# Waits of a per-sample matrix multiply chained from engine to engine, and the waits for its stores put behind the block

**Trace summary.** How to read it: one execution, slowest core, us unless ns; L and a number is a source line. 1 busy time by engine, 2 the same in 40 slices (tenths; PEclk the granted TensorE clock), 3 DMA queues, 4 the chain that set the end, 5 groups by cost and what they waited for, 6 DMA issues and landing times.

```text
span 322.8 us, 3365 instructions
## 1 busy us (share of the span) xinstructions
PE 243.8 (76%) x1088; PEld 110.6 (34%) x1088; DVE 160.5 (50%) x131; ACT 133.8 (41%) x132; POOL 55.1 (17%) x140
## 2 busy tenths in 40 slices
PE   3489999999978766888966687868798666878300
PEld 3334444444643322334322233323343222333100
DVE  0417677676674535452646643555536356435500
ACT  1015565566663424443534432434624244324300
POOL 5041222221221111110101111111101011100000
PEclk9879999999999998997999997989979999979855
DMA  7999999999999999999999999999999999999994
GB/s 289 425 420 420 404 429 424 426 428 425 427 428 426 428 427 428 429 425 429 427 427 427 428 427 426 429 426 427 428 426 428 428 426 427 428 426 428 427 428 208
DMA packets 17558, 134.80 MB, mean 418 GB/s; under 512 B 1041, under 2 KB 1042, under 8 KB 1170
## 3 DMA queue, kind: packets, MB, share of 16 engines
q1 hardware_dynamic: 8848, 67.64, 49.9%
q10 hardware_dynamic: 8706, 67.11, 49.2%
HBM read 67.63 MB, written 67.11 MB: 417 GB/s over the span
## 4 chain that ended last, share of the span: by engine, by line
DMA 60%; PE 27%; issue 2%; DVE 2%; POOL 1%; DVEq 1%; POOLq 0%; ACTq 0%; SPq 0%
DMA out<-ring 39%; PE products L170 25%; DMA ring<-x 21%; PE products L149 2%; DVE ring L198 1%; POOL pick L108 1%; DVEq L41 1%; DVE table L186 1%; POOL selected L133 0%; POOLq L128 0%; POOL ones L101 0%; DVE pick L182 0%; DVEq L193 0%; SPq L96 0%; ACTq L222 0%
## 5 line engine op out<-in xcount | busy, mean ns | idle before, releaser
L170 PE MATMUL products<-ring,selected 64*128 64x512 f32 x1024 | 237.2, 617 | 52.5 <-DMA ring<-x 46.6
L198 DVE COPY ring<-products 64x1024 f32<-64x1024 f32 x128 | 156.4, 1222 | 132.1 <-PE products L170 130.1
L214 ACT COPY ring<-products 64x1024 f32<-64x1024 f32 x128 | 128.7, 1006 | 163.3 <-PE products L170 161.6
L170 PEld LDWEIGHTS products<-ring,selected 64*128 64x128 f32 x1024 | 105.1, 195 | 184.3 <-issue 115.3
L133 POOL COPY selected<-table 64x256 f32 x128 | 50.7, 396 | 226.5 <-PE products L170 197.7
L149 PE MATMUL products<-loaded,pick 32*128 32x256 f32 x64 | 6.5, 588 | 4.9 <-DVE pick L182 4.9
L214 ACT ACT_TABLE_LOAD x4 | 5.1, 1283 | 6.0 <-DVE ring L198 2.9
L149 PEld LDWEIGHTS products<-loaded,pick 32*128 32x128 f32 x64 | 5.5, 310 | 5.5 <-POOL pick L108 4.8
L186 DVE TENSOR_TENSOR table<-products,unit 128x1024 f32<-128x1024 f32 x2 | 3.7, 1928 | 6.8 <-PE products L149 6.8
L108 POOL TENSOR_SCALAR_AFFINE_SELECT pick<-ones 32x512 f32<-32x512 f32 x4 | 2.6, 658 | 0.3
L182 DVE COPY pick<-pick 128x512 f32<-128x512 f32 x1 | 0.4, 426 | 4.3 <-POOL pick L108 4.3
## 6 DMA issues: line engine op xcount, KB each, us to landing
ring<-x SPq DMA_DIRECT2D x32, 2048.0 KB, 23.1
out<-ring ACTq DMA_DIRECT2D x32, 2048.0 KB, 43.7
loaded<-weights SPq DMA_DIRECT2D x1, 512.0 KB, 3.6
subject_row<-subjects ACTq DMA_DIRECT2D x1, 0.5 KB
```

What stands on the lines that cost most here:

```text
L170: last = nc.tensor.matmul(products[:, b, g, n * BANK:(n + 1) * BANK], selected[part, k, e * mixed:(e + 1) * mixed], ring[part, s, e * time ...
L198: nc.vector.tensor_copy(ring[0:HALF, s, b * times:(b + 1) * times], products[b * HALF:(b + 1) * HALF, s % PSUM_BUFS, 0, :]).then_inc(even_ ...
L214: nc.scalar.copy(ring[HALF:channels, s, b * times:(b + 1) * times], products[b * HALF:(b + 1) * HALF, s % PSUM_BUFS, 1, :]).then_inc(odd_d ...
```

**Timings so far.**

| what | value |
|---|---|
| time, median of 3 runs (lowest, highest) | 323.73 us (323.39, 324.32) |
| time of the profiled execution | 324.45 us |
| span of the profile | 322.8 us |
| TensorE matmuls (PE) | 243.8 us busy, 76% |
| VectorE (DVE) | 160.5 us, 50% |
| ScalarE (ACT) | 133.8 us, 41% |
| GpSimd (POOL) | 55.1 us, 17% |
| mean granted TensorE clock | 0.929 of full speed |
| DMA, 134.80 MB | mean 418 GB/s |
| TensorE matmuls idle before them for x | 46.6 us in 21 waits |
| chain of waits that ended last | DMA 60%, PE 27% |

**Computes.**

```python
# x: (128, 128, 1024) float32, subjects: (128,) int32 in 0..7, weights: (8, 128, 128) float32
w = weights[subjects]
x = x + jnp.einsum('bct,bcd->bdt', x, w)
```

**Modification.** Three things change. GpSimd's selection for the second sample of a span's first tile waits for that span's x, VectorE's last copy of a tile waits for the selections of the tile two further on, and ScalarE's last copy of a span waits for VectorE's copies. TensorE keeps only its waits for the two copies. Before the loop VectorE waits for the first two tiles' selections, and only then releases the PSUM buffers to TensorE; GpSimd's wait for the buffer moves ahead of the register load. The block is closed by a `with`, and ScalarE's waits for the stores stand behind it.

```diff
-        block = ctx.enter_context(nc.Block())
+        with nc.Block() as block:
@@ gpsimd, in the loop over tiles @@
+                        pool.wait_ge(product_ready[(s - SELECT_BUFS) % TILES_PER_TURN], turn + 1)
                         for g in range(2):
                             part = slice(g * HALF, (g + 1) * HALF)
                             subject = pool.value_load(...)
-                        if g == 0:
-                            pool.wait_ge(product_ready[(s - SELECT_BUFS) % TILES_PER_TURN], turn + 1)
+                            if g == 1 and s % SPAN == 0:
+                                pool.wait_ge(x_loaded[s // SPAN], turn * DMA + DMA)
                             nc.gpsimd.tensor_copy(selected[part, k:k + 1, :],
                                                   table[part, bass.ds(subject, 1), :]).then_inc(weights_selected[s], 1)
@@ gpsimd, behind the loop @@
+                for s in range(PSUM_BUFS):
+                    pool.sem_inc(weights_selected[s], 2)
@@ tensor, in the loop over tiles @@
-                    if s % SPAN == 0:
-                        pe.wait_ge(x_loaded[s // SPAN], turn * DMA + DMA)
-                    pe.wait_ge(weights_selected[s], 2 * turn + 2)
@@ vector @@
-            for s in range(TILES_PER_TURN - PSUM_BUFS, TILES_PER_TURN):
-                dve.sem_inc(even_drained[s], 2)
@@ vector, ahead of the loop @@
+                for s in range(PSUM_BUFS):
+                    dve.wait_ge(weights_selected[s], 2)
+                    dve.sem_inc(even_drained[s - PSUM_BUFS], 2)
@@ vector, in the loop @@
                         for b in range(2):
+                            if b == 1:
+                                dve.wait_ge(weights_selected[(s + PSUM_BUFS) % TILES_PER_TURN],
+                                            2 * turn + 2 + 2 * ahead(s, PSUM_BUFS))
                             nc.vector.tensor_copy(ring[0:HALF, ...], products[...]).then_inc(even_drained[s], 1)
@@ scalar, in the loop @@
                         for b in range(2):
+                            if b == 1 and s % SPAN == SPAN - 1:
+                                act.wait_ge(even_drained[s], 2 * turn + 2 + 2 * ahead(s, PSUM_BUFS))
                             nc.scalar.copy(ring[HALF:channels, ...], products[...]).then_inc(odd_drained[s], 1)
                         if s % SPAN == SPAN - 1:
                             act.wait_ge(odd_drained[s], 2 * turn + 2 + 2 * ahead(s, PSUM_BUFS))
-                        act.wait_ge(even_drained[s], 2 * turn + 2 + 2 * ahead(s, PSUM_BUFS))
...
-            for s in range(0, TILES_PER_TURN, SPAN):
-                act.wait_ge(stored[s // SPAN], turns * DMA)
+        for s in range(0, TILES_PER_TURN, SPAN):
+            nc.scalar.wait_ge(stored[s // SPAN], turns * DMA)
```

More of the change, by code:

```diff
@@ L81, in ahead @@
             return int(s >= TILES_PER_TURN - buffers)
-        block = ctx.enter_context(nc.Block())
-        @block.sync
-        def _(sp):
-            sp.dma_start(loaded[:], weights.rearrange("n (h l) d -> (n h) (l d)", l=SIDE)).then_inc(weights_loaded, DMA)
-            for s in range(0, TILES_PER_TURN, SPAN):
-                sp.dma_start(ring[:, s:s + SPAN], x_rows[:, s:s + SPAN, :]).then_inc(x_loaded[s // SPAN], DMA)
-            with sp.Fori(0, turns - 1) as turn:
-                for s in range(0, TILES_PER_TURN, SPAN):
[L93 to L129, removed]
-                        if g == 0:
-                            pool.wait_ge(product_ready[(s - SELECT_BUFS) % TILES_PER_TURN], turn + 1)
-                        nc.gpsimd.tensor_copy(selected[part, k:k + 1, :],
-                                              table[part, bass.ds(subject, 1), :]).then_inc(weights_selected[s], 1)
@@ L177, in _ @@
-        @block.vector
-        def _(dve):
-            for s in range(TILES_PER_TURN - PSUM_BUFS, TILES_PER_TURN):
-                dve.sem_inc(even_drained[s], 2)
[L181 to L219, removed]
-                        act.wait_ge(even_drained[s], 2 * turn + 2 + 2 * ahead(s, PSUM_BUFS))
[L221 to L224, removed]
-                act.wait_ge(stored[s // SPAN], turns * DMA)
@@ new lines, in subject_mix_kernel, with _ @@
+        with nc.Block() as block:
+            @block.sync
+            def _(sp):
+                sp.dma_start(loaded[:], weights.rearrange("n (h l) d -> (n h) (l d)", l=SIDE)).then_inc(weights_loaded, DMA)
+                for s in range(0, TILES_PER_TURN, SPAN):
+                    sp.dma_start(ring[:, s:s + SPAN], x_rows[:, s:s + SPAN, :]).then_inc(x_loaded[s // SPAN], DMA)
+                with sp.Fori(0, turns - 1) as turn:
+                    for s in range(0, TILES_PER_TURN, SPAN):
+                        tile = turn * TILES_PER_TURN + s
+                        sp.wait_ge(stored[s // SPAN], turn * DMA + DMA)
+                        sp.dma_start(ring[:, s:s + SPAN], x_rows[:, bass.ds(tile + TILES_PER_TURN, SPAN), :]
+                                     ).then_inc(x_loaded[s // SPAN], DMA)
+            @block.gpsimd
+            def _(pool):
+                nc.gpsimd.memset(ones[:], 1.0).then_inc(ones_ready, 1)
+                pool.wait_ge(ones_ready, 1)
+                for j in range(quarters):
+                    part = slice(j * QUARTER, (j + 1) * QUARTER)
+                    if j:
+                        pool.wait_ge(pick_ready, j)
+                    nc.gpsimd.affine_select(pick[part, :, :, 0, :], ones[part, :], [[1, pairs], [-HALF, 2], [-1, HALF]],
+                                            ALU.is_equal, 0.0, base=0, channel_multiplier=4).then_inc(pick_ready, 1)
+                pool.wait_ge(pick_ready, quarters)
+                for g in range(2):
+                    part = slice(g * HALF, (g + 1) * HALF)
+                    if g:
+                        pool.wait_ge(unit_ready, g)
+                    nc.gpsimd.affine_select(unit[part, :], ones[part, :wide], [[1, 2], [-1, mixed]],
+                                            ALU.is_equal, 0.0, base=0, channel_multiplier=2).then_inc(unit_ready, 1)
+                pool.wait_ge(subjects_loaded, DMA)
+                pool.wait_ge(table_ready, 2)
+                with pool.Fori(0, turns) as turn:
+                    for s in range(TILES_PER_TURN):
+                        k = s % SELECT_BUFS
+                        tile = turn * TILES_PER_TURN + s
+                        pool.wait_ge(product_ready[(s - SELECT_BUFS) % TILES_PER_TURN], turn + 1)
+                        for g in range(2):
+                            part = slice(g * HALF, (g + 1) * HALF)
+                            subject = pool.value_load(subject_row[0:1, bass.ds(2 * tile + g, 1)]).with_bounds(
+                                min_val=0, max_val=n_subjects - 1)
+                            if g == 1 and s % SPAN == 0:
+                                pool.wait_ge(x_loaded[s // SPAN], turn * DMA + DMA)
+                            nc.gpsimd.tensor_copy(selected[part, k:k + 1, :],
+                                                  table[part, bass.ds(subject, 1), :]).then_inc(weights_selected[s], 1)
+                for s in range(PSUM_BUFS):
+                    pool.sem_inc(weights_selected[s], 2)
+            @block.tensor
+            def _(pe):
+                for s in range(TILES_PER_TURN - SELECT_BUFS, TILES_PER_TURN):
+                    pe.sem_inc(product_ready[s], 1)
+                pe.wait_ge(pick_ready, quarters)
+                pe.wait_ge(pick_doubled, 1)
+                pe.wait_ge(weights_loaded, DMA)
+                for n in range(2):
+                    for r in range(pairs):
+                        for j in range(quarters):
+                            part = slice(j * QUARTER, (j + 1) * QUARTER)
+                            at = j * BANK + n * wide
+                            last = nc.tensor.matmul(
+                                weights_by_pair[:, at:at + wide],
+                                pick[part, r, n].rearrange("p g q -> p (g q)"),
+                                loaded[part, r * wide:(r + 1) * wide],
+                                start=(r == 0), stop=(r == pairs - 1))
+                last.then_inc(weights_spread, 1)
+                with pe.Fori(0, turns) as turn:
+                    for s in range(TILES_PER_TURN):
+                        k, b = s % SELECT_BUFS, s % PSUM_BUFS
+                        last_user = (s - PSUM_BUFS) % TILES_PER_TURN
+                        for n in range(banks):
+                            for e in range(2):
+                                for g in range(2):
+                                    part = slice(g * HALF, (g + 1) * HALF)
+                                    if n == 0 and e == 0:
+                                        pe.wait_ge((even_drained, odd_drained)[g][last_user], 2 * turn + 2)
+                                    last = nc.tensor.matmul(
+                                        products[:, b, g, n * BANK:(n + 1) * BANK],
```

(50 more changed lines are left out.)

**Effect.** The kernel needs nearly the same time, 0.29% less.

The changed kernel took 323.22 us (median of 11 runs, 322.55 to 323.60). Eleven runs of the kernel before had a median of 324.21 us (323.39 to 324.67). The ratio is 0.9971, 95% interval 0.9961 to 0.9980, which is 0.94 us less (324.21 x 0.0029), from 0.65 to 1.26. It is a small gain, but clear of noise. The gain is taken from this ratio, here and in the experiments, and not from the two medians, which differ by 0.99 us here.

What follows compares the result with a forecast made beforehand. The prediction took the DMA to bound the kernel, 134.8 MB at 427 GB/s in 316 us. The loop's moved waits counted nothing and the block's end saved 0.4: 323.7 - 0.4 = 323.3 us, range 322.3 to 324.4.

Steps and rivals of the forecast that it cites:

- No change within 0.3%: Whole kernel: time stays within 0.3% of before, chance 0.68, against 0.22 for faster and 0.10 for slower.
- The DMA bounds the kernel: Loads and stores: 134.8 MB at 427 GB/s are 316 us, and TensorE waits for the DMA.
- none of the moved waits in the loop lies on the path that sets the end: Loop: the change takes waits from TensorE and hangs them on other engines, none of it on the path setting the end.
- Selection and last copy come before the first matmul: After a load lands: 1.7 to 2 us with handoffs, plus 7.14 us of matmuls, 9.1 us, still under 9.9.
- A store goes out 15 us after its load: Stores in the loop: issued near 15 us after their load, not 9.9; more than four queued, so DMA engines stay fed.
- The last store: End of the loop: issued at 303.90 before, it comes 2 us later and still joins a queue.
- The block's end: After the last bytes: the closing handshake runs while stores drain, worth 0.2 to 0.6 of 0.8 us.
- The way to slower: Loop: 9.1 us chain plus lowered clock passes 9.9 us, stores bunch, DMA empty 2 to 3 us: 326 us; slower 0.10.

**Why the prediction was right, and which term was too small.**

The main cause first. Most of the gain of 0.94 us (0.65 to 1.26) comes from the end of the kernel: the block's closing handshake, in which the engines wait for each other, ran after the last store had landed, and can now run while the stores are still under way. With only ScalarE's waits for the stores moved behind the block the kernel was 0.87 us faster (0.58 to 1.20; 0.65 by the means of the runs). It has two parts: in the profiles 0.90 us from the last DMA packet to the close of the span became 0.45 us, and the mean device time beyond the span fell from 1.69 to 1.36 us. Together 0.78 us. The waits chained from engine to engine in the loop brought 0.42 us (0.13 to 0.75) when they were the only change, and the cause of that is open.

- *No change within 0.3% as the likeliest case, 323.3 us forecast.* The time was 323.22 us and the ratio 0.9971, a gain of 0.29%, at the very edge of that case. The absolute time was met partly because two offsets cancelled: the kernel before stood at 324.21 us in eleven runs where three had given 323.73, and the gain was 0.94 us where 0.4 was forecast.
- *The DMA bounds the kernel and none of the moved waits in the loop lies on the path that sets the end.* The first half held: the stretch from 44 to 316 us moved at 428 GB/s before and after. The second half held only roughly. It put the chained waits at nothing, and alone they made the kernel 0.42 us faster (0.13 to 0.75), little beside the waits they shift in every span, but as much as the whole forecast gain.
- *Selection and last copy come before the first matmul, 1.7 to 2 us, 9.1 us per pair, under the 9.9 us between loads.* Measured 1.71 us from the selection's start to the first matmul, and 7.24 us for the pair. The pair started no later than before (293.84 against 294.01 us). The prediction had left out that loads might land sooner: a load was in flight for 20.4 us where it was 23.1 (22.9 and 24.1 in two other kernels with the loop of before), x of the last pair landed 1.9 us sooner, and that paid for the added steps. Why loads take less is not shown. Later stores alone don't do it: with stores held back to some 20 us after their load a load took 24.8 us.
- *A store goes out 15 us after its load instead of 9.9, and the queue stays fed.* Measured 15.2 us, with stores 39.4 us in flight instead of 43.7. With stores held back to some 20 us after their load, 33.5 us in flight, the kernel was still no slower (ratio 0.9994, 0.9984 to 1.0004). The last store was forecast 2 us later and came 0.9 us later, at 304.80 us. From the landing of its x it took 12.7 us where it had taken 9.9: 1.7 us ahead of the first matmul as forecast, and 1.1 us more at the end, where ScalarE's last copy now follows VectorE's, which the forecast had left out. That x landed 1.9 us sooner took most of it back. The DMA was busy until 318 us in any case.
- *The block's end is worth 0.2 to 0.6 us.* This is the term that was mis-sized. Behind the last packet it was right: 0.45 us. The step that failed was to look for the cost between the last packet and the close of the span only. Another 0.33 us lay outside the span, where the page has no line, and shows only when the runs' device times are set beside their spans: 1.64 to 1.74 us more in every run with the waits inside the block, 1.28 to 1.40 us in every run with them behind it.
- *The way to slower, a lowered clock that makes stores bunch.* It did not come. The granted clock was 0.933 in the profiled run after and 0.929 before, and from the sixth slice of the span to the last but one the DMA moved 422 GB/s or more.

How the 0.45 us come about was tested from the other side: three empty blocks added behind the last store, so three more closing handshakes, made the kernel 0.97 us slower (0.62 to 1.36), and the stretch between last packet and close grew from 0.90 to 1.90 us, so 0.33 us for each. The 0.1 us between 0.33 and 0.45 us is not explained. Why the time beyond the span fell is argued and not shown: engines other than ScalarE may be released from the handshake early and go on to what follows the kernel's own program, while ScalarE alone waits for the stores. The Trainium skill, in "Runtime: NRT & Kernel Launch", section "The ~15µs preamble/postamble breakdown", lists work that the runtime places behind a kernel, a reset of the semaphores and a barrier among it. No run here shows those instructions; the runs show only that 0.33 us of such time went away with the move, and that the three added handshakes left it at 1.67 us.

What stays open is the 0.42 us of the chained waits. It lies ahead of the last packet (with these waits as the only change the mean span was 322.00 against 322.38 us, and the time from the last packet to the close stayed at 0.90 us), and it is near the noise. The run with stores delayed twice as much did not reproduce it, but its interval, up to 0.52 us faster, does not exclude it. The ratios give 0.87 us for the moved waits and 0.42 us for the chained ones, 1.29 us against 0.94 us for both together; the means of the runs give 0.65 and 0.40 us, so 1.05 us. The sums agree within the intervals of the two, and how the 0.94 us divide between them is known to a few tenths of a microsecond only.

**What to carry to other kernels.**

In a kernel that ends on its stores, look at what still has to happen after the last DMA packet: here each handshake added there was paid in full, 0.33 us, and the one that could run before the stores had landed gave its time back. Let one engine alone wait for the stores, after everything else is closed; here that gave 0.65 to 0.87 us, once per execution. And where the DMA is saturated with a deep queue, reordering the waits of compute engines can move little: here stores went out 5.3 us later and the time moved by 0.42 us. Read the queue depth (time in flight over time per transfer, here 43.7 us over 9.9 us for a store) before costing it.

**What the runs showed of the hardware.**

- Some DMA engine seems to finish long after most of the others. In the changed kernel nearly all bytes have moved by 318.3 us, and from then on the traffic thins out to single packets, the last data packets 0.3 us apart, which is by estimate the pace of one of sixteen engines at 427 GB/s with 8 KB packets (8.2 KB / 26.7 GB/s). These are its windows:

```profile
318.00:318.30 0.30, 0.00 (x0) 0.00 (x0) 0.00 (x0) 0.00 (x0) 0.00 (x0) 0.50 0.72 300
318.30:318.60 0.30, 0.00 (x0) 0.00 (x0) 0.00 (x0) 0.00 (x0) 0.00 (x0) 0.50 0.33 137
...
319.00:320.00 1.00, 0.00 (x0) 0.00 (x0) 0.00 (x0) 0.00 (x0) 0.00 (x0) 0.50 0.14 57
320.00:321.00 1.00, 0.00 (x0) 0.00 (x0) 0.00 (x0) 0.00 (x0) 0.00 (x0) 0.50 0.06 25
```

  A share of 0.14 is about two engines of sixteen, one of 0.06 is one. The last 3 us of the DMA's time, in every profile here, belong to such stragglers, three times what the change won. The Trainium skill, in "DMA: Bandwidth & Descriptors", section "Latency and other measured facts", says that DMA engines 7 and 15 are usually slower than the rest, and ties this to descriptors made in software. The two queues of the large transfers are of the kind hardware_dynamic in this trace, and yet one or two engines seem to lag, by about 3 us in 322; which ones they are no run here shows.
- Time beyond the span is steady enough to be read: for the changed kernel it varied by 0.12 us over eleven runs while the total varied by 1.05 us, so a shift of 0.33 us in it is seen at once.
- An empty block behind the last store, which is a closing handshake and no work, cost 0.33 us.
